# Piecewise GELU stage: fraction from bit operations on VectorE, one GpSimd addition placed beside PSUM operations, two results kept in PSUM, steps one piece later

## The diff under test

GpSimd's subtraction goes: VectorE takes the low six bits of hb itself, by a bitwise and/or that yields a float of QUARTERS plus four times the fraction, and the constant (QUARTERS) is subtracted in the operation that multiplies by the rise. The rise pg - gl is written back into pg in PSUM, so this multiplication reads one operand from PSUM; the rounded output is written back into po in PSUM instead of to ob in SBUF. On VectorE, the steps on hb come at lag 1 instead of 0, the rise and the product at lag 3 instead of 2, the rounding at lag 4 instead of 3 and at the end of a slot instead of its beginning. GpSimd's sum (lag 3) also waits until the rounding of the piece before it is done. The residual sum moves from slot 3 to slot 0 of the next step; the layer norm's matmuls and its square come a slot later.

```diff
--- before.py
+++ after.py
@@ -968,6 +968,8 @@
     N = NB * SEQ
     FINE = 1.5 * 2 ** 23 / 256
     KNOTS = 64
+    QUARTERS = 1.5 * 2 ** 23 / 64
+    QUARTERS_BITS = 0x48400000
     xres = S["x"]
     with ExitStack() as ctx:
         def sb(name, shape, dt=F32):
@@ -986,11 +988,9 @@
         left = sb("left", [128, 2, N])
         frac = sb("frac", [128, 4, N])
         gl = sb("gl", [128, 4, N])
-        rise = sb("rise", [128, 2, N])
         y = sb("y", [128, 2, N])
         at_left = sb("at_left", [128, 1])
         at_right = sb("at_right", [128, 1])
-        ob = sb("ob", [128, N])
         t1 = sb("t1", [128, N])
         t2 = sb("t2", [128, N])
         t3 = sb("t3", [128, N])
@@ -1007,8 +1007,7 @@
 
         peh = tr("peh", "h")
         knots = tr("knots", "left right")
-        vfix = tr("vfix", "x left")
-        pfrac = tr("pfrac", "f")
+        vfix = tr("vfix", "x left f")
         vslope = tr("vslope", "d t")
         padd = tr("padd", "y")
         vround = tr("vround", "y")
@@ -1045,8 +1044,10 @@
                 def step(g, p, main, tail, late):
                     if tail:
                         back = at_columns(sp, (g - 1) * N, N)
-                        if begun(g - 2):
-                            sp.wait_ge(*vsum.at("s", g - 2))
+                        if begun(g - 3):
+                            wait_all(sp, vsum.at("s", g - 3), (load_t, 16 * (g - 1)))
+                        elif begun(g - 2):
+                            sp.wait_ge(load_t, 16 * (g - 1))
                         sp.dma_start(xt[:, 1 - p, :], xres[:, back]).then_inc(load_t, 16)
                     if main and not (isinstance(g, int) and g + 1 >= G):
                         ahead = at_columns(sp, (g + 1) * N, N)
@@ -1070,16 +1071,11 @@
 
                 def step(g, p, main, tail, late):
                     for k in range(FC):
-                        if u := unit(g, k, 1, main, tail):
-                            _, j, r = u
-                            pool.wait_ge(*vfix.at("left", r))
-                            if begun(r - 4):
-                                pool.wait_ge(*padd.at("y", r - 4))
-                            gp.tensor_tensor(frac[:, j, :], hb[:, j % 2, :], left[:, j % 2, :], ALU.subtract
-                                             ).then_inc(*pfrac.step("f"))
-                        if u := unit(g, k, 2, main, tail):
+                        if u := unit(g, k, 3, main, tail):
                             _, j, r = u
                             pool.wait_ge(*vslope.at("t", r))
+                            if begun(r - 1):
+                                pool.wait_ge(*vround.at("y", r - 1))
                             if begun(r - 2):
                                 pool.wait_ge(*pe2.at("o", r - 2))
                             gp.tensor_tensor(y[:, j % 2, :], frac[:, j, :], gl[:, j, :], ALU.add
@@ -1092,6 +1088,11 @@
 
                 def step(g, p, main, tail, late):
                     for k in range(FC):
+                        if late and k == 1:
+                            pe.wait_ge(*vsum.at("s", g - 2))
+                            if begun(g - 3):
+                                pe.wait_ge(*vo.at("out", g - 3))
+                            mm(pc[:], S["center"], t1[:], start=True, stop=True).then_inc(*peo.step("center"))
                         if u := unit(g, k, 0, main, tail):
                             _, j, r = u
                             if j == 0:
@@ -1100,20 +1101,15 @@
                                 pe.wait_ge(*vfix.at("x", r - 2))
                             mm(ph[j % 2][:], W["w1"][:, 128 * j:128 * (j + 1)], xf[:, p, :], start=True, stop=True
                                ).then_inc(*peh.step("h"))
-                        if late and k == 0:
-                            pe.wait_ge(*vsum.at("s", g - 2))
-                            pe.wait_ge(vo.sem, g - 2) if begun(g - 3) else None
-                            mm(pc[:], S["center"], t1[:], start=True, stop=True).then_inc(*peo.step("center"))
-                        if late and k == 1:
+                        if late and k == 2:
                             pe.wait_ge(*so.at("sq", g - 2))
                             mm(pv[:], S["mean"], t2[:], start=True, stop=True).then_inc(*peo.step("var"))
-                        if u := unit(g, k, 3, main, tail):
+                        if u := unit(g, k, 4, main, tail):
                             gu, j, r = u
-                            pu = p if k >= 3 else 1 - p
                             pe.wait_ge(*vround.at("y", r))
                             if j == 0 and begun(gu - 2):
-                                pe.wait_ge(*vobround.at("o", gu - 2))
-                            mm(po[pu][:], W["w2"][:, 128 * j:128 * (j + 1)], y[:, j % 2, :], start=j == 0,
+                                pe.wait_ge(*vsum.at("s", gu - 2))
+                            mm(po[1 - p][:], W["w2"][:, 128 * j:128 * (j + 1)], y[:, j % 2, :], start=j == 0,
                                stop=j == FC - 1).then_inc(*pe2.step("o"))
                 drive3(pe, step)
 
@@ -1132,10 +1128,10 @@
                                 act.wait_ge(*padd.at("y", r - 4))
                             A(gl[:, j, :], left[:, j % 2, :], ACT.Gelu, bias=at_left[:]).then_inc(*knots.step("left"))
                             if begun(r - 2):
-                                act.wait_ge(*vslope.at("d", r - 2))
+                                act.wait_ge(*vslope.at("t", r - 2))
                             A(pg[j % 2][:], left[:, j % 2, :], ACT.Gelu, bias=at_right[:]
                               ).then_inc(*knots.step("right"))
-                        if late and k == 0:
+                        if late and k == 1:
                             act.wait_ge(*peo.at("center", g - 2))
                             A(t2[:], pc[:], ACT.Square).then_inc(*so.step("sq"))
                         if late and k == 2:
@@ -1157,25 +1153,29 @@
                     for k in range(FC):
                         if u := unit(g, k, 3, main, tail):
                             _, j, r = u
-                            dve.wait_ge(*padd.at("y", r))
-                            V.tensor_scalar(y[:, j % 2, :], y[:, j % 2, :], FINE, FINE, ALU.add, ALU.subtract
-                                            ).then_inc(*vround.step("y"))
-                        if u := unit(g, k, 2, main, tail):
-                            _, j, r = u
                             dve.wait_ge(*knots.at("right", r))
-                            V.tensor_tensor(rise[:, j % 2, :], pg[j % 2][:], gl[:, j, :], ALU.subtract
+                            V.tensor_tensor(pg[j % 2][:], pg[j % 2][:], gl[:, j, :], ALU.subtract
                                             ).then_inc(*vslope.step("d"))
-                            dve.wait_ge(*pfrac.at("f", r))
+                            dve.wait_ge(*vfix.at("f", r))
                             dve.wait_ge(*vslope.at("d", r))
-                            V.scalar_tensor_tensor(out=frac[:, j, :], in0=frac[:, j, :], scalar=4.0,
-                                                   in1=rise[:, j % 2, :], op0=ALU.mult, op1=ALU.mult
+                            V.scalar_tensor_tensor(out=frac[:, j, :], in0=frac[:, j, :], scalar=QUARTERS,
+                                                   in1=pg[j % 2][:], op0=ALU.subtract, op1=ALU.mult
                                                    ).then_inc(*vslope.step("t"))
-                        if u := unit(g, k, 0, main, tail):
+                        if late and k == 0:
+                            dve.wait_ge(*pe2.at("o", FC * (g - 1) - 1))
+                            V.tensor_scalar(po[p][:], po[p][:], W["b2"], FINE, ALU.add, ALU.add
+                                            ).then_inc(*vobround.step("o"))
+                            dve.wait_ge(*vobround.at("o", g - 2))
+                            dve.wait_ge(load_t, 16 * (g - 1))
+                            if begun(g - 3):
+                                dve.wait_ge(*peo.at("center", g - 3))
+                            V.scalar_tensor_tensor(out=t1[:], in0=po[p][:], scalar=FINE, in1=xt[:, p, :],
+                                                   op0=ALU.subtract, op1=ALU.add).then_inc(*vsum.step("s"))
+                        if u := unit(g, k, 1, main, tail):
                             _, j, r = u
                             dve.wait_ge(*peh.at("h", r))
                             if begun(r - 2):
-                                dve.wait_ge(*pfrac.at("f", r - 2))
-
+                                dve.wait_ge(*vfix.at("f", r - 2))
                             V.tensor_scalar(hb[:, j % 2, :], ph[j % 2][:], W["b1"][:, j:j + 1], FINE, ALU.add, ALU.add
                                             ).then_inc(*vfix.step("x"))
                             dve.wait_ge(*vfix.at("x", r))
@@ -1183,21 +1183,20 @@
                                 dve.wait_ge(*knots.at("right", r - 2))
```

(19 more changed lines are left out.)

## The program it belongs to

```python
def float2fix(x, bits):                      # round to multiples of 2**-bits
    return jnp.round(x * 2.0**bits) / 2.0**bits

def pwlin_gelu_basic(x, bits_in, bits_out):
    xq = float2fix(x, bits_in)
    y = jnp.interp(xq, _PWL_X, _PWL_Y)       # _PWL_X = linspace(-4, 4, 33), _PWL_Y = exact GELU there
    y = jnp.where(xq > 4.0, xq, jnp.where(xq < -4.0, 0.0, y))
    return float2fix(y, bits_out)

h = jnp.einsum('bsd,df->bsf', x, w1) + b1
h = float2fix(h, 8)
h = pwlin_gelu_basic(h, 8, 8)
h = float2fix(h, 8)
out = float2fix(jnp.einsum('bsf,fd->bsd', h, w2) + b2, 8)
x = _layernorm(x + out, axis=-1)
...
```

## Baseline

| | |
|---|---|
| time, median of 3 runs | 3429.18 us (3422.32 to 3443.01) |
| the profiled execution: its time, its span | 3427.96 us, 3426.2 us |
| the GELU phase in the span: first GELU to last GpSimd sum (start) | 1466.9 to 1727.0 us |
| busy share of the span | PE 90%, ACT 59%, DVE 52%, PEld 48%, POOL 34% |

### Profiler output for the unedited kernel

How to read it: one execution, slowest core, us unless ns; L and a number is a source line. 1 busy time by engine, 2 the same in 40 slices (tenths; PEclk the granted TensorE clock), 3 DMA queues, 4 the chain that set the end, 5 groups by cost and what they waited for, 6 DMA issues and landing times. The chain is left out here.

```text
span 3426.2 us, 44444 instructions
## 1 busy us (share of the span) xinstructions
PE 3085.8 (90%) x12374; PEld 1646.6 (48%) x12374; DVE 1765.3 (52%) x2607; ACT 2024.2 (59%) x4072; POOL 1152.1 (34%) x954
## 2 busy tenths in 40 slices
PE   5888888799999999966779999999998879999998
PEld 2333333477777777722234444444444634444443
DVE  5999999455555555589933433333333521111111
ACT  5777776366666666545557777777775523333333
POOL 4788788122222222256623333333332100000000
PEclk8999999799999999988889999999999979999999
DMA  3545544000000000011100000000000300000000
GB/s 97 170 144 167 155 156 149 30 16 21 21 18 21 17 22 17 14 42 52 43 22 14 14 14 14 18 14 14 14 14 31 137 34 19 18 18 28 18 19 12
DMA packets 104265, 159.18 MB, mean 46 GB/s; under 512 B 11904, under 2 KB 44560, under 8 KB 104208
## 3 DMA queue, kind: packets, MB, share of 16 engines
q1 hardware_dynamic: 97872, 144.89, 12.5%
q10 hardware_dynamic: 6336, 13.60, 1.3%
HBM read 85.77 MB, written 4.72 MB: 26 GB/s over the span
## 5 line engine op out<-in xcount | busy, mean ns | idle before, releaser
L1355 POOL TENSOR_TENSOR d_pr<-d_pr,d_keep 128x512 f32<-128x512 f32 x256 | 320.4, 1273 | 566.7 <-ACT d_pr L1513 566.7
L770 POOL TENSOR_TENSOR b_pn<-b_e,b_inv 128x616 f32<-128x616 f32 x128 | 161.4, 1261 | 603.2 <-DVE b_inv L951 603.2
L256 POOL TENSOR_TENSOR a_bx<-a_bcopy,a_drive_u 128x512 f32<-128x512 f32 x256 | 320.2, 1271 | 18.1 <-DVE a_state L523 11.5
L523 DVE TENSOR_TENSOR_SCAN a_state<-a_decay,a_bx 128x512 f32<-128x512 f32 x256 | 311.0, 1215 | 5.7 <-POOL a_bx L256 5.4
L276 PE MATMUL a_py<-a_prod,consts 128*128 128x512 f32 x512 | 285.0, 640 | 2.8 <-DVE a_t L503 1.4
L1922 PE MATMUL f_ph<-f_hb,wb 128*128 128x512 f32 x512 | 232.8, 598 | 6.4 <-ACT f_hb L1955 6.4
L1922 PE MATMUL f_ph<-f_ha,wb 128*128 128x512 f32 x512 | 229.0, 596 | 2.3 <-DVE f_ha L1984 2.3
L454 ACT ACTIVATE a_decay<-a_delta,neg_a 128x508 f32<-128x508 f32 x256 | 174.5, 682 | 73.2 <-DVE a_state L523 73.0
L926 DVE TENSOR_REDUCE b_peak<-b_pscore 128x8 f32<-128x616 f32 x128 | 102.3, 799 | 215.7 <-PE b_pscore L807 215.7
L876 ACT ACTIVATE b_yy<-b_py,y_bias 128x154 f32<-128x154 f32 x512 | 169.4, 382 | 67.8 <-PE b_py L816 67.5
L1577 DVE TENSOR_SCALAR d_ln<-d_pn 128x512 f32<-128x512 f32 (+1 forms) x160 | 101.8, 636 | 197.6 <-PE d_pn L1408 197.6
(11 more groups left out here) (281 smaller groups left out, 6492.0 us busy)
## 6 DMA issues: line engine op xcount, KB each, us to landing
a_bcopy<-rows SPq DMA_DIRECT2D x256, 256.0 KB, 3.5
wb<-in_wb ACTq DMA_DIRECT2D x14, 480.0 KB, 4.2
a_xf<-in_x SPq DMA_DIRECT2D x16, 256.0 KB, 4.2
a_xt<-in_x ACTq DMA_DIRECT2D x16, 256.0 KB, 3.6
x<-a_xo SPq DMA_DIRECT2D x16, 256.0 KB, 2.3
b_xf<-x SPq DMA_DIRECT2D x32, 128.0 KB, 2.0
b_xt<-x SPq DMA_DIRECT2D x32, 128.0 KB, 2.0
x<-b_xo SPq DMA_DIRECT2D x32, 128.0 KB, 2.0
```

The costliest lines, as they stand in the source:

```text
L256: gp.tensor_tensor(bx[:, k % 4, :], bcopy[:, k % 4, :], drive_u[:, p, :], ALU.mult).then_inc(*bxt.step("bx"))
L523: V.tensor_tensor_scan(state[:, j % 2, :], decay[j % 2][:], bx[:, j % 4, :], 0.0, ALU.mult, ALU.add).then_inc(*vs.step("scan"))
L770: gp.tensor_tensor(heads(pn[:, j % 2, :]), heads(e[:, j % 2, :]), over(inv[:, j % 2, :], CTX), ALU.mult).then_inc(*pnt.step("n"))
L1355: gp.tensor_tensor(half, half, keep[:].unsqueeze(1).to_broadcast([128, QP, SEQ]), ALU.mult).then_inc(*gmt.step(f"m{odd}"))
```

## Timing with the edit

New time over old: 0.9953, so close to no change.

The changed kernel takes 3412.19 us, the median of 5 runs from 3407.8 to 3414.89, against 3429.18 us before. The ratio is 0.9953, with a 95% interval from 0.9935 to 0.997: about half a per cent faster, and clear of the scatter. The profiled execution took 3414.89 us, at a span of 3413.2 us.

What follows compares the result with a forecast made beforehand. VectorE was taken to bound the GELU phase: 18 us saved over 64 pieces, up to 26 with overlap, against 3 for fill and 5 for the factor, leaving about 10 to 23. Forecast 3411 us, range 3395 to 3432.

Steps and rivals of the forecast that it cites:

- VectorE sets the pace of the GELU phase: GELU phase: VectorE is the limit, busy 38 of 40 us, against TensorE 26 to 27, ScalarE and GpSimd 22 to 26.
- Two of its operations were held by GpSimd, and one with an operand in PSUM was not: GELU pieces: masking 924 ns mean, 427 shortest; product 903 and 691; the rise stays at 679 beside GpSimd's work.
- The step that failed: GELU pieces: halved, later GpSimd work frees the masking, 497 ns less; the new bit operation adds about 427.
- 212 ns a piece off for the product: Product in each GELU piece, now with an operand in PSUM: falls from 903 ns to its shortest, 691.
- 497 ns off for the masking: Masking in each GELU piece: falls from 924 ns to its shortest, 427.
- 427 for the bit operation: VectorE's new bit operation in each GELU piece: adds about 427 ns, taken from the masking's shortest.
- 18 to 26 us gross: GELU phase: 282 ns less a piece, 18 us over 64 pieces; up to 26 us as short operations overlap.
- the longer fill: Start of the pipeline: every step a piece later lengthens the fill by about 3 us.
- the output's wait for the layer norm's factor: Slot 3: factor comes behind two GELUs and a 1283 ns table load; perhaps 0.3 us a group, 5 us over 16.
- The stated 10 to 23 us: Whole kernel: the net time expected to come off after the losses, about 10 to 23 us.
- a lower clock for more of the phase: TensorE at low clock, its matmuls the limit: 15 us of that gives 3444 us; slower by over 1%: chance 0.06.
- dearer writes to PSUM: In-place PSUM writes costing VectorE more than operations into SBUF: slower, no size given; slower by over 1%: chance 0.06.

## Looking back

### Why the prediction was right, and which of its steps was not

- **VectorE sets the pace of the GELU phase: right.** The prediction started from VectorE being busy for 38 of 40 us. The gain came out of its time for a piece, which went from 3.64 to 3.13 us where no other engine delays it. The phase became 13.24 us shorter in the profiles, and the span 13.0.
- **Two of its operations were held by GpSimd, and one with an operand in PSUM was not: right, and shown.** The masking went from 924 ns to 427 and the product from 903 to 689, about their shortest of before. With nothing else changed but the place of GpSimd's sum, released beside work on SBUF alone instead of beside work with an operand in PSUM, the kernel took 3465.59 us (ratio 1.0109) in place of 3412.19 (0.9953). The Trainium skill, in SBUF — State Buffer, section "Who interferes with whom", states such a rule: "A DVE instruction with two SBUF inputs contends with a GpSimd instruction that reads SBUF", and so does one in a two-port mode, while whoever comes second is blocked until the first is done. The traces agree in who is held and until when: held operations ended 0.27 to 0.30 us (masking, bit operation) and 0.54 to 0.56 us (product) after GpSimd's, however long they had been held, and the product with one operand in PSUM took 686 to 690 ns in all 64 pieces. Ports and modes themselves do not show in a trace.
- **The main cause of the measured gain is the rise being left in PSUM, so that the product is no longer held.** The kernel before with this part alone took 3414.19 us, a ratio of 0.996 (0.9948 to 0.9973) against 0.9953 (0.9935 to 0.997) for the whole change. The whole change without it took 3427.84 us, a ratio of 1.0006 (0.9991 to 1.0021): no gain left. In the profiles, one execution of each kernel, the GELU phase took 278.99 us before, 266.26 with this part alone, 265.75 with the whole change and 281.45 with all of it but this part.
- **The step that failed is what the rest of the change was to add.** The prediction took 212 ns a piece off for the product, which is 13.6 us over 64 pieces and about right: the rise in PSUM alone made the phase 12.73 us shorter. It took 497 ns off for the masking, by GpSimd's halved work and the new place of its sum together, and paid 427 for the bit operation by which the work is halved. The new place, with the later steps, is enough: with the subtraction back on GpSimd and all else as changed, both its operations fit beside VectorE's work with an operand in PSUM, the masking took 491 ns in the mean, and VectorE was rid of the bit operation. That kernel took 3409.0 us (0.9946, 0.9929 to 0.9962), which the times cannot tell from the change; in the profiles its phase was 7.35 us shorter. So taking the fraction off GpSimd bought nothing that can be measured, and may have cost some us. All that the change has beyond the rise does shorten a piece further (3.36 us with the rise alone in PSUM, 3.13 with all), but gives nearly all of it back in waits: a group took 15.68 us with the rise alone and 15.62 with all.
- **The time came out right in part by luck, as errors cancelled.** Expected were 18 to 26 us gross, less 3 for the longer fill and 5 for the output's wait for the layer norm's factor. (The stated 10 to 23 us takes only the fill off the upper figure; with both off it is 18.) The pieces gave more: 4 x (3.64 - 3.13) = 2.04 us a group, less 0.27 because one product in four had not been held before (it took 0.69 us there, against 0.97 in the others), so 1.77 us a group or 28 us. From the residual sum of one group to that of the next the profiles show 16.46 us before (1490.85 to 1721.27 for 14 groups) and 15.62 after (1488.20 to 1706.85), so 0.84 us remain of the 1.77. Of the 0.93 us lost, the wait for the factor is 0.24 (3.3 us from 1480 to 1700 us), which makes about 4 us over 16 groups, near the 5 expected; TensorE is 0.54, by the next point; and 0.15 us is not accounted for. The fill did not show as a loss: outside these 14 groups the phase is 1.5 us shorter.
- **The term that was missing from the sum is TensorE,** which stood only in the sentence on how the time could end on the other side, as a lower clock for more of the phase. Its clock was not lower on the whole (0.86 in the mean from 1500 to 1700 us, 0.87 before), and yet VectorE's operation on hb waited 6.4 us for it, against 0.9 before. TensorE sat idle for 3.5 to 3.9 us in 13 of 14 groups, in the slot that now also has the residual sum, and after one of these stretches its granted clock was 0.54, mostly the lower level of 1.2 GHz. But the kernel before had an idle stretch of 3.2 to 3.6 us in each of these groups too, with slow matmuls behind some of them. What is new is that VectorE is there sooner. In both kernels three matmuls follow the stretch, among them the layer norm's first, and VectorE needs the third of them, by w1: before the change 5.2 to 5.3 us after the stretch ends, now 4.1 to 4.6. The three together take 2.8 us at the higher level and up to 5.5 at the lower. In the five groups where all three were slow (1.78 to 2.08 us each) VectorE waited 1.0 to 1.4 us; in a group where they took 1.02 to 1.12 us each, behind 3.74 us of idle time, it did not wait. With the layer norm's matmul moved back one slot, into the idle stretch, the wait was gone, a group took 15.08 us in place of 15.62, the phase was 8.31 us shorter than with the change, and the kernel took 3404.09 us (0.9933, 0.9916 to 0.9949). That interval overlaps the change's, so the size of this gain rests on the profiles. With the matmul left in its slot but behind the one by w1, the wait fell to 1.4 us and the phase was 6.25 us shorter than with the change, though the median, 3410.21 us from 3400.87 to 3419.4, hardly shows it. So the long wait needed three things: VectorE there sooner, the layer norm's matmul ahead in the queue, and the lower clock.
- **The other way to end slower, dearer writes to PSUM, did not come:** the rise took 692 ns in place of 679, and the rounding of the output 753 in place of 735.

### What to carry to other kernels

Where VectorE and GpSimd work side by side, look at where VectorE's operands lie before moving work between the engines: one operand left in PSUM freed an operation from GpSimd's time, with a change of a few lines, and gave as much in the measured time as the whole rearrangement. Where GpSimd's operation cannot be avoided, release it by the event that starts a run of operations with an operand in PSUM; 1.27 us of it in the wrong place cost 53 us over 64 pieces. When an engine is freed, count what it will wait for next: behind an idle stretch of TensorE, queue first the matmul that the busiest engine needs next, or put one that can come early into the stretch. The subtraction back on GpSimd together with the layer norm's matmul in the idle stretch was not run.

### What the hardware showed that was not expected

- Rewriting a PSUM tile in place cost VectorE next to nothing: 692 ns against 679 for the same subtraction into SBUF.
- A bitwise operation on 512 int32 elements in SBUF took 420 to 427 ns, as little as the float rounding of the same size (415 to 420), and was held by GpSimd in the same way, up to 1.50 us.
- GpSimd's two operations back to back, 2.6 us of its time in a piece, hardly delayed VectorE as long as they lay beside work with an operand in PSUM: the masking took 491 ns in the mean.
